# LayerNorm before each layer: feature statistics by bn_stats and bn_aggr in quarters, the normalisation moved from VectorE to ScalarE

### What is the reference?

```python
def _layernorm(x, axis=-1, eps=1e-05):
    m = jnp.mean(x, axis=axis, keepdims=True)
    v = jnp.var(x, axis=axis, keepdims=True)
    return (x - m) / jnp.sqrt(v + eps)
...
x = x + _L0_gnn_ref(_layernorm(x, axis=-1), adj, L0_gnn_W1, L0_gnn_W2, L0_gnn_b)
x = x + _L0_ffn_ref(_layernorm(x, axis=-1)[None], L0_ffn_Wg, ...)[0]
x = x + _L1_gnn_ref(_layernorm(x, axis=-1), adj, L1_gnn_W, L1_gnn_a)
x = x + _L1_ffn_ref(_layernorm(x, axis=-1)[None], L1_ffn_hl_w, ...)[0]
x = x + _L2_gnn_ref(_layernorm(x, axis=-1), adj, L2_gnn_H_v)
x = x + _L2_ffn_ref(_layernorm(x, axis=-1)[None], L2_ffn_router_w1, ...)[0]
x = x + _L3_gnn_ref(_layernorm(x, axis=-1), adj, L3_gnn_W, L3_gnn_b)
x = x + _L3_ffn_ref(_layernorm(x, axis=-1)[None], L3_ffn_router_w, ...)[0]
```

### What was edited?

The mean and variance of each tile come from one bn_stats and one bn_aggr on VectorE, eight tiles at a time (a quarter). ScalarE takes the root of variance plus eps for a quarter, VectorE inverts it and forms the shift -mean * rstd, and ScalarE writes the 32 normalised tiles one by one as x * rstd + shift. The transposes stay as they were. The copies of the even banks stay on ScalarE, those of the odd banks go to VectorE.

```diff
--- before.py
+++ after.py
@@ -146,16 +146,18 @@
 
     nc = core.nc
     x, xn, xT = core.x, core.xn, core.xT
+    C, CT = 4, T // 4
     with ExitStack() as own:
         def sb(name, shape):
             return own.enter_context(nc.sbuf_tensor(f"{tag}_{name}", shape, FP32))
-        mean, var, rstd = sb("mean", [P, T]), sb("var", [P, T]), sb("rstd", [P, T])
-        sq = xT[:, :].rearrange("p (t d) -> p t d", d=D)
-        centred, squared = core.sem(tag + "centred"), core.sem(tag + "squared")
-        var_ready, std_ready = core.sem(tag + "var_ready"), core.sem(tag + "std_ready")
+        part, both = sb("part", [P, T, 6]), sb("both", [P, T, 2])
+        rstd, shift, eps = sb("rstd", [P, T]), sb("shift", [P, T]), sb("eps", [P, 1])
+        measured, std_ready = core.sem(tag + "measured"), core.sem(tag + "std_ready")
+        scaled = core.sem(tag + "scaled")
         normed, turned, copied = core.sem(tag + "normed"), core.sem(tag + "turned"), core.sem(tag + "copied")
+        copied_act = core.sem(tag + "copied_act")
         loaded = core.sem(tag + "w_loaded")
-        projected, dma_in = core.sem(tag + "projected"), core.sem(tag + "dma_in")
+        projected = core.sem(tag + "projected")
         w = proj[0].shape[1] if proj else 0
 
         with nc.Block() as block:
@@ -170,28 +172,39 @@
 
             @block.vector
             def _(dve):
-                nc.vector.tensor_reduce(mean[:, :], x[:, :, :], AX.X, ALU.add)
-                dve.drain()
-                nc.vector.tensor_scalar(mean[:, :], mean[:, :], 1.0 / D, None, ALU.mult)
-                dve.drain()
-                for h in range(2):
-                    a = slice(h * T // 2, (h + 1) * T // 2)
-                    nc.vector.tensor_tensor(xn[:, a, :], x[:, a, :], over(mean[:, a], D),
-                                            ALU.subtract).then_inc(centred, 1)
-                for h in range(2):
-                    a = slice(h * T // 2, (h + 1) * T // 2)
-                    dve.wait_ge(squared, h + 1)
-                    nc.vector.tensor_reduce(var[:, a], sq[:, a, :], AX.X, ALU.add)
-                dve.drain()
-                nc.vector.tensor_scalar(var[:, :], var[:, :], 1.0 / D, EPS_LN, ALU.mult,
-                                        ALU.add).then_inc(var_ready, 1)
-                dve.wait_ge(std_ready, 1)
-                nc.vector.reciprocal(rstd[:, :], rstd[:, :])
-                dve.drain()
-                for g in range(G):
-                    a = slice(g * GT, (g + 1) * GT)
-                    nc.vector.tensor_tensor(xn[:, a, :], xn[:, a, :], over(rstd[:, a], D),
-                                            ALU.mult).then_inc(normed, 1)
+                nc.vector.memset(eps[:, :], EPS_LN)
+
+                def measure(c):
+                    for t in range(c * CT, (c + 1) * CT):
+                        nc.vector.bn_stats(part[:, t, :], x[:, t, :])
+                    dve.drain()
+                    for t in range(c * CT, (c + 1) * CT):
+                        nc.vector.bn_aggr(both[:, t, :], part[:, t, :])
+                    dve.drain().then_inc(measured, 1)
+
+                def scales(c):
+                    a = slice(c * CT, (c + 1) * CT)
+                    dve.wait_ge(std_ready, c + 1)
+                    nc.vector.reciprocal(rstd[:, a], rstd[:, a])
+                    dve.drain()
+                    nc.vector.scalar_tensor_tensor(shift[:, a], both[:, a, 0], -1.0, rstd[:, a], ALU.mult,
+                                                   ALU.mult).then_inc(scaled, 1)
+
+                def take(g):
+                    dve.wait_ge(turned, g + 1)
+                    nc.vector.tensor_copy(xT[:, g * GW:(g + 1) * GW], core.psum[g % 4][:, :]).then_inc(copied, 1)
+
+                measure(0)
+                measure(1)
+                scales(0)
+                measure(2)
+                scales(1)
+                measure(3)
+                scales(2)
+                take(1)
+                scales(3)
+                for g in (3, 5, 7):
+                    take(g)
                 if proj:
                     dve.wait_ge(projected, 1)
                     bank = core.psum[6][:, 0:T * w].rearrange("p (t w) -> p t w", w=w)
@@ -203,29 +216,50 @@
 
             @block.scalar
             def _(act):
-                for h in range(2):
-                    a = slice(h * T // 2, (h + 1) * T // 2)
-                    act.wait_ge(centred, h + 1)
-                    nc.scalar.activation(sq[:, a, :], xn[:, a, :], ACT.Square).then_inc(squared, 1)
-                act.wait_ge(var_ready, 1)
-                nc.scalar.activation(rstd[:, :], var[:, :], ACT.Sqrt).then_inc(std_ready, 1)
-                for g in range(G):
+                def root(c):
+                    a = slice(c * CT, (c + 1) * CT)
+                    act.wait_ge(measured, c + 1)
+                    nc.scalar.activation(rstd[:, a], both[:, a, 1], ACT.Sqrt, bias=eps[:, 0:1]).then_inc(std_ready, 1)
+
+                def norm(c):
+                    act.wait_ge(scaled, c + 1)
+                    for t in range(c * CT, (c + 1) * CT):
+                        last = nc.scalar.activation(xn[:, t, :], x[:, t, :], ACT.Identity, bias=shift[:, t:t + 1],
+                                                    scale=rstd[:, t:t + 1])
+                        if t % GT == GT - 1:
+                            last.then_inc(normed, 1)
+
+                def take(g):
                     act.wait_ge(turned, g + 1)
                     nc.scalar.activation(xT[:, g * GW:(g + 1) * GW], core.psum[g % 4][:, :],
-                                         ACT.Copy).then_inc(copied, 1)
+                                         ACT.Copy).then_inc(copied_act, 1)
+
+                root(0)
+                root(1)
+                norm(0)
+                root(2)
+                take(0)
+                norm(1)
+                root(3)
+                take(2)
+                norm(2)
+                take(4)
+                norm(3)
+                take(6)
 
             @block.tensor
             def _(pe):
                 for g in range(G):
                     pe.wait_ge(normed, g + 1)
                     if g >= 4:
-                        pe.wait_ge(copied, g - 3)
+                        pe.wait_ge(copied if g % 2 else copied_act, g // 2 - 1)
                     for r in range(GT):
                         last = nc.tensor.transpose(core.psum[g % 4][:, r * P:(r + 1) * P],
                                                    xn[:, g * GT + r, :], core.ident[:, :])
                     last.then_inc(turned, 1)
                 if proj:
-                    pe.wait_ge(copied, G)
+                    pe.wait_ge(copied, G // 2)
+                    pe.wait_ge(copied_act, G // 2)
                     pe.wait_ge(loaded, 16 * len(loads))
                     for t in range(T):
                         last = nc.tensor.matmul(core.psum[6][:, t * w:(t + 1) * w],
```

### What did one profiled run look like?

One profiled execution on the slowest core, in us unless ns is written; L12 is line 12 of the kernel. 1 busy time (PEld: TensorE's weight loads), 2 busy tenths in 40 slices (PEclk: granted clock), 3 DMA queues, 4 the chain that ended last, 5 costly groups with the idle time before them and its releaser, 6 DMA issues. The chain is left out here.

```text
span 5326.0 us, 78231 instructions
## 1 busy us (share of the span) xinstructions
PE 4552.5 (85%) x28240; PEld 2655.0 (50%) x28240; DVE 3422.1 (64%) x5310; ACT 2732.3 (51%) x3209; POOL 817.2 (15%) x1641
## 2 busy tenths in 40 slices
PE   7778878868999989999899998999639887786999
PEld 3666668853333333333333333333228884574776
DVE  8875578856666456664566644666169986886444
ACT  6644467745555535555455554555326654563322
POOL 6100000023311233112321123211000000001000
PEclk9989989979999979999899998999859998897999
DMA  2750134400000000000000000000014420391000
GB/s 88 268 194 0 64 111 154 153 28 1 1 1 1 1 1 1 1 1 1 1 1 1 1 1 1 1 1 1 1 79 174 158 95 13 145 332 60 0 0 16
DMA packets 36059, 285.63 MB, mean 54 GB/s; under 512 B 5989, under 2 KB 16797, under 8 KB 19197
## 3 DMA queue, kind: packets, MB, share of 16 engines
q1 hardware_dynamic: 35837, 282.82, 14.7%
HBM read 280.71 MB, written 2.10 MB: 53 GB/s over the span
## 5 line engine op out<-in xcount | busy, mean ns | idle before, releaser
L1944 DVE TENSOR_REDUCE l1f_pm<-banks 128x1 f32<-128x512 f32 (+3 forms) x2304 | 1375.9, 642 | 808.9 <-PE banks L1708 480.2
L1811 ACT ACTIVATE l1f_PT<-banks 128x1024 f32<-128x1024 f32 (+3 forms) x1152 | 1064.2, 951 | 947.8 <-PE banks L1733 727.2
L1749 PE MATMUL banks<-l1f_PT,l1f_V 128*64 128x512 f32 (+3 forms) x4608 | 1060.1, 582 | 0.0
L1708 PE MATMUL banks<-l1f_kT,l1f_qT 96*128 96x512 f16 (+3 forms) x2304 | 814.9, 388 | 110.4 <-POOLq L1852 43.1
L1733 PE MATMUL banks<-l1f_qT,l1f_kT 99*128 99x512 f16 (+3 forms) x2304 | 664.6, 366 | 2.1 <-ACT l1f_qT L1802 1.9
L1708 PEld LDWEIGHTS banks<-l1f_kT,l1f_qT 96*128 96x128 f16 x2304 | 225.4, 100 | 687.4 <-DVE l1f_pm L1944 325.4
L1749 PEld LDWEIGHTS banks<-l1f_PT,l1f_V 128*64 128x64 f32 x4608 | 285.2, 138 | 508.6 <-issue 432.6
L1733 PEld LDWEIGHTS banks<-l1f_qT,l1f_kT 99*128 99x128 f16 x2304 | 213.3, 99 | 181.5 <-ACT l1f_PT L1811 36.2
L1313 PE MATMUL banks<-l1g_R,l1a_PT 128*128 128x129 f32 x2048 | 260.8, 281 | 32.4 <-ACT l1a_PT L1244 23.0
L1313 PE MATMUL banks<-l2g_R,l2a_PT 128*128 128x129 f32 x2048 | 257.5, 279 | 32.1 <-ACT l2a_PT L1244 28.6
L1313 PEld LDWEIGHTS banks<-l1g_R,l1a_PT 128*128 128x128 f32 x2048 | 243.7, 195 | 47.0 <-ACT l1a_PT L1244 30.3
(11 more groups left out here) (421 smaller groups left out, 7544.9 us busy)
## 6 DMA issues: line engine op xcount, KB each, us to landing
l0a_tiles<-adjT_dram SPq DMA_DIRECT2D x32, 2048.0 KB, 8.7
l1a_tiles<-adj_dram SPq DMA_DIRECT2D x32, 2048.0 KB, 8.3
l2a_tiles<-adj_dram SPq DMA_DIRECT2D x32, 2048.0 KB, 8.3
l3a_tiles<-adjT_dram SPq DMA_DIRECT2D x32, 2048.0 KB, 8.6
l3f_w<-L_ffn_w_dram SPq DMA_DIRECT2D x2, 1364.0 KB
out_dram<-x_nat SPq DMA_DIRECT2D x1, 2048.0 KB, 8.7
l2f_w<-L_ffn_expert_w_dram SPq DMA_DIRECT2D x3, 384.0 KB, 5.1
l0f_w<-L_ffn_W_dram SPq DMA_DIRECT2D x1, 1024.0 KB, 5.7
```

Source lines behind the costliest of these rows:

```text
L1708: last = nc.tensor.matmul(bank[:, 0:width], h.qT[0:STACK, u // QS % QBUFS, e, r * P:(r + 1) * P], h.kT[0:STACK, n % 2, c * GW:c * GW + wid ...
L1749: last = nc.tensor.matmul(core.psum[7][ee * VW:(ee + 1) * VW, lo:GW], h.V[:, n % 2, j, :], h.PT[:, k % SLOTS, ee, lo:GW], start=(j == 0), ...
L1811: nc.scalar.activation(h.PT[:, k % SLOTS, :, lo:GW], core.banks[:, b:b + 2, lo:GW], ACT.Exp, scale=ROOT).then_inc(s["exped"], 1)
L1944: nc.vector.tensor_reduce(h.pm[:, r, c:c + 1], ring_bank(x)[:, 0:width], AX.X, ALU.max).then_inc(s["m_read"], 1)
```

### How long did it take before?

| what | value |
|---|---|
| profiled execution | 5327.76 us |
| its span | 5326.0 us |
| VectorE busy | 3422.1 us (64%) |
| ScalarE busy | 2732.3 us (51%) |
| TensorE (PE) busy | 4552.5 us (85%) |
| 256 transposes of the norm stages (L224) | 47.8 us, 374 ns each |
| 64 bank copies by ScalarE (L214) | 36.1 us, 600 ns each |
| first normalisation by VectorE (L193) in each of the eight stages, us from the start | 26.5, 373.9, 630.5, 1158.0, 3950.1, 4407.9, 4596.6, 4841.9 |

### What was predicted before the run?

One chain bounds each norm stage, VectorE's passes taking 18.3 of 22.3 us. With the change the last norm ends at 18.3 us, transposes and a copy make 20.1; 2.2 us saved, eight times 18 us, gives 5309 us, range 5288 to 5328.

### Faster or slower?

About level: a run takes 0.25% more time than it did.

The changed kernel takes 5341.16 us (median of 8 runs, 5325.85 to 5342.52), the kernel before 5325.91 us in its 8 (5322.51 to 5328.2). The ratio is 1.0025, with a 95% interval of 1.0016 to 1.0035: slower by a quarter of a per cent, above the forecast range.

What follows compares the result with a forecast made beforehand.

Steps and rivals of the forecast that it cites:

- whatever the stage gains or loses counts in full: Norm stages: nothing else of the layer can start, so a stage's change counts eight times; 178 us of 5327 at stake.
- ScalarE's norm: Norm stage: 32 ScalarE instructions of 128 columns with a scale per partition, 0.27 us each, 2.2 us a quarter.
- ScalarE's first norm: Norm stage: ScalarE waits for the scales first and normalises the first quarter from 6.2 us.
- One bn_stats: Statistics on VectorE: a bn_stats of 128 estimated at 0.20 us.
- one bn_aggr: Statistics on VectorE: put between a 59 ns memset and a 0.18 us instruction, at 0.12 us.
- table load: ScalarE, between root and Identity: loads would also make the kernel slower; less likely, Copy and Square needed none after a root.
- The feared way to a slower kernel: Norm stage: non-overlapping statistics, 4 us a quarter; VectorE paces, stage about 24.5 us, kernel 5344 us; slower overall 0.16.

### Why was the prediction wrong?

The kernel was forecast at 5309 us, 18 us faster; it took 5341.16 against 5325.91 us, ratio 1.0025 (1.0016 to 1.0035). The miss has two parts. The eight norm stages gained 3.9 us instead of 18, and the layers behind them, which the forecast took as unchanged, lost 18.8 us.

- **The main cause, which the forecast didn't hold at all: TensorE's clock behind the stage.** The forecast took a norm stage as closed, "whatever the stage gains or loses counts in full", and let the layers behind it be as before. They weren't. Cut at the stages, the two traces show the stages 3.9 us shorter in sum (176.9 to 173.0) and the untouched rest of the program 18.8 us longer (5137.2 to 5156.0). Before, 32 transposes ran back to back at the end of the stage (32 in 6.24 us in the third), the clock rose before their end, and the next 30 us had a granted clock of 1.00. After, groups of four come as ScalarE finishes them, with idle time of 0.4 to 1.1 us between. The granted clock stays at 0.50 in that stage, the lower level of 1.2 GHz, and is 0.79 over the next 30 us. There the first eight matmuls of the layer take 2.08 us for 1.16.
- **That is shown in two ways.** With useless transposes that keep TensorE busy in the changed stages, the rest fell to 5136.9 us and the kernel to 0.9984 of the one before. With no added work but the transposes held back until they could run in one piece, the rest was 5138.2 us and the kernel 0.9997 of the one before. The third stage's granted clock was 0.50 with the gaps and 0.92 with the gaps filled. The Trainium skill, "TensorE: Matmul & The Clock Gate", Part 1, says that the clock is set by how busy the array has been lately; the 0.50 and 0.92 agree.
- **The term that was mis-sized: ScalarE's norm.** The forecast took 0.27 us for 128 columns, from instructions with one operand per partition. The norm has two, scale and shift, and takes 3.18 / 8 = 0.40 us. With the shift left out it took 0.31 us, and a stage 18.9 us. Over 32 norms the 0.13 us make some 4 us a stage. The stage came out 1.5 us above the forecast, 21.6 us for 20.1: ScalarE's first norm starts 5.5 us into the stage instead of 6.2, and between the quarters' norms lie 1.5 us in sum where the forecast held 3.3. The Trainium skill, "ScalarE: Activation LUTs", section "What ACT_TABLE_LOAD costs", gives about 93 ns for each such operand; the 0.09 us measured agrees. The other 0.04 us, from 0.27 to 0.31, are not explained.
- **What was right.** One bn_stats took 0.21 us (forecast 0.20), one bn_aggr 0.08 us (0.12), and no table load came between root and Identity. VectorE did get less to do, 13.15 us instead of 18.92 in the third stage. The feared way to a slower kernel, statistics that don't overlap and make VectorE pace the stage, did not come; that its 5344 us lies near the measured time is chance.
- **What the restructuring is worth by itself.** With TensorE kept busy in both kernels, the old stages sum to 168.3 us and the new ones to 169.5 us; with the transposes held back and all copies on VectorE the new ones sum to 167.6 us. Moving the work from four long VectorE passes to 32 short ScalarE instructions was worth nothing that these traces show; one bottleneck replaced another of about the same length.
- **Open.** The attention layer behind the fourth stage holds 4.6 of the 18.8 us, but its length differed by up to 14.4 us among six traces, so that part isn't shown to be the clock's. Nor is the share of each other layer: behind the third stage, busy TensorE brought back 2.4 of the 4.7 us lost, the held-back transposes all of them (504.4 us, where the kernel before had 505.1). One of the eight runs of the changed kernel took 5325.85 us at a mean granted clock of 0.924 where the others had 0.921 or 0.922. That fits a run that lost less to the clock, but it has no trace that shows where.

### What carries over to other kernels?

Before spreading a dense burst of TensorE work so that it "overlaps" a slower producer, look at the granted clock behind it: if the next stage is bound by TensorE, a burst that ends at the upper level can be worth more than an earlier start, as the held-back transposes were here. When moving a pass to ScalarE, price the instruction with as many per-partition operands as it will have, from a row that has them. And cut both traces at the edges of the changed stage first: that the stage got faster and the untouched rest slower was visible before any experiment.

### What was not expected of the hardware?

- Useless work paid: 768 extra transposes (109.2 us of TensorE's busy time) took the changed kernel from 1.0025 to 0.9984 of the kernel before, and 320 (55.7 us) took the kernel before to 0.9988.
- Transposes alone are enough to raise the clock: with TensorE kept busy, the third stage held 128 transposes and no other matmul, and its granted clock was 0.92.
- One operand per partition costs an ACTIVATE about 0.09 us: with 128 columns 0.40 us with scale and shift and 0.31 us with the scale alone; with 512 columns a mean of 687 ns with a bias (Gelu, Relu) and 597 ns without (Silu).
